# A mixture-of-experts layer: from eight experts over all rows to 23 gathered blocks, added back by accumulating indexed DMAs

**Trace summary.** The page is one execution under the profiler, slowest core; times in us unless marked ns, Lnnn a source line. Parts: engine busy times, 40 slices in busy tenths (PEclk is TensorE's granted clock), DMA queues, the critical chain, the costliest instruction groups (busy, mean ns, idle before and its releaser), DMA issues.

```text
span 1375.4 us, 21522 instructions
## 1 busy us (share of the span) xinstructions
PE 1340.6 (97%) x7664; PEld 1161.8 (84%) x7664; DVE 521.5 (38%) x1078; ACT 479.9 (35%) x972; POOL 293.2 (21%) x218
## 2 busy tenths in 40 slices
PE   5999999999999999999999999999999997899998
PEld 4898888888888888888889898989898986678886
DVE  6233333333333333434343424243433336743332
ACT  3333333333333333333333333323333334433332
POOL 3111111111111111111111111111111113344444
PEclk9999999999999999999999999999999999999999
DMA  4111111111111111110101111111111112012111
GB/s 185 39 43 43 43 42 42 42 42 42 42 42 42 42 42 42 41 34 26 35 33 42 42 42 42 42 42 42 42 42 42 42 42 85 0 39 77 40 45 62
DMA packets 16988, 63.11 MB, mean 46 GB/s; under 512 B 1728, under 2 KB 5824, under 8 KB 12608
## 3 DMA queue, kind: packets, MB, share of 16 engines
q1 hardware_dynamic: 16960, 62.74, 13.0%
HBM read 60.64 MB, written 2.10 MB: 46 GB/s over the span
## 4 chain that ended last, share of the span: by engine, by line
PE 82%; issue 8%; POOL 7%; DVE 1%; ACT 0%; DMA 0%; POOLq 0%; SPq 0%; ACTq 0%; DVEq 0%
PE ps_proj L738 13%; PE ps_proj L740 13%; PE ps_proj L739 13%; PE ps_vo L738 9%; PE ps_vo L739 9%; PE ps_vo L740 9%; POOL xs L343 6%; PE ps_o L816 4%; PE ps_s L768 4%; PE ps_o L821 4%; PE ps_kv L811 3%; PE ps_t L766 2%; POOL xs L334 1%; POOL yacc L331 1%; DMA xs<-x 0%
## 5 line engine op out<-in xcount | busy, mean ns | idle before, releaser
L738 PE MATMUL ps_proj<-xl,wh 128*128 128x512 f32 x768 | 324.5, 423 | 1.9 <-DVE xl L558 1.9
L740 PE MATMUL ps_proj<-xh,wl 128*128 128x512 f32 x768 | 302.4, 394 | 0.0
L739 PE MATMUL ps_proj<-xh,wh 128*128 128x512 f32 x768 | 300.1, 391 | 0.0
L389 ACT ACTIVATE kn<-ps_t,cst 128x128 f32<-128x128 f32 x252 | 92.8, 368 | 516.8 <-PE ps_t L766 516.7
L601 DVE TENSOR_TENSOR pm<-ps_s,cst 128x128 f32<-128x128 f32 x252 | 73.4, 291 | 374.3 <-PE ps_s L768 374.3
L298 POOL TENSOR_TENSOR sqacc<-sqacc,sq 128x512 f32<-128x512 f32 x64 | 82.7, 1293 | 537.0 <-ACT sq L373 537.0
L310 POOL TENSOR_TENSOR qdT<-qT,cst 128x512 f32<-128x512 f32 x64 | 97.5, 1524 | 404.1 <-ACT qT L421 216.9
L738 PE MATMUL ps_vo<-wl,xh 128*128 128x256 f32 (+1 forms) x576 | 181.0, 314 | 2.5 <-DVE wl L563 2.5
L740 PEld LDWEIGHTS ps_proj<-xh,wl 128*128 128x128 f32 x768 | 144.5, 188 | 34.2
L740 PE MATMUL ps_vo<-wh,xl 128*128 128x256 f32 (+1 forms) x576 | 171.2, 297 | 0.0
L739 PE MATMUL ps_vo<-wh,xh 128*128 128x256 f32 (+1 forms) x576 | 170.7, 296 | 0.0
(11 more groups left out here) (120 smaller groups left out, 2045.0 us busy)
## 6 DMA issues: line engine op xcount, KB each, us to landing
raw<-weights SPq DMA_DIRECT2D x34, 1280.0 KB, 5.8
raw<-experts SPq DMA_DIRECT2D x7, 1024.0 KB, 6.7
cst<-head_consts SPq DMA_DIRECT2D x32, 129.5 KB, 2.1
xs<-x SPq DMA_DIRECT2D x8, 256.0 KB, 5.6
v<-b_exp SPq DMA_DIRECT2D x8, 256.0 KB, 3.5
out<-xs SPq DMA_DIRECT2D x8, 256.0 KB, 2.0
qT<-w_gate SPq DMA_DIRECT2D x1, 256.0 KB
tri_sb<-tri SPq DMA_DIRECT2D x1, 32.0 KB
```

Of the source, the lines that this page charges most:

```text
L389: nc.scalar.activation(kn[:, :], pst[:, 0:HD], ACT.Copy, scale=cst[prev][:, KD:KD + 1]).then_inc(kn_ready, 1)
L738: nc.tensor.matmul(ps, stat[0], mov[1], start=first, stop=False)
L739: nc.tensor.matmul(ps, stat[0], mov[0], start=False, stop=False)
L740: return nc.tensor.matmul(ps, stat[1], mov[0], start=False, stop=last)
```

**Timings so far.**

- time, median of 3 runs: 1377.3 us (1376.63 to 1377.3)
- span of the profiled execution: 1375.4 us
- TensorE matmul, busy: 1340.6 us (97%)
- VectorE, busy: 521.5 us (38%)
- ScalarE, busy: 479.9 us (35%)
- GpSimd, busy: 293.2 us (21%)
- DMA, mean over the span: 46 GB/s

**Task.**

```python
def _L0_ffn_ref(x, W_gate, b_gate, W_e, b_e):       # 8 experts, TOP_K = 2
    logits = x @ W_gate + b_gate
    _, top_idx = jax.lax.top_k(logits, TOP_K)
    y_all = jax.nn.relu(jnp.einsum('bsd,edh->bseh', x, W_e) + b_e)
    y = jnp.take_along_axis(y_all, top_idx[..., None], axis=2)
    return y.mean(axis=2)
x = x + _L0_attn_ref(_layernorm(x, axis=-1), ...)
x = x + _L0_ffn_ref(_layernorm(x, axis=-1), ...)
```

**Change tried.** Each token goes only through its two experts. The routing is computed per pair of tiles; small matmuls count, for each token, its place among the rows of its expert. GpSimd scatters each normalised row (with its token number in an extra column) by an indirect DMA to two places of a DRAM buffer `sorted_rows`, with 1024 rows for each expert, blanked during the head loop. Then 23 blocks of 128 rows are read back: the first block of each expert, and 15 more from a table made on the chip (2 x 1024 / 128 + 8 - 1 = 23). Each block is transposed, split, multiplied by its expert, biased and halved after the relu. The residual rows are stored to the output first; then each block's 128 rows are added to their tokens' output rows by an indirect DMA that accumulates, issued by GpSimd after the one before has landed. Blank rows go to 128 extra output rows. All experts' split weights stay in SBUF, in the space that the heads' buffers leave, and all of GpSimd's scaling of `yacc` goes to ScalarE. The logits are plain float32 matmuls rather than three float32r ones.

```diff
...
+PEELED = HEADS - 2
+REGION = TOKENS
+BLOCKS = TOP_K * TOKENS // P + EXPERTS - 1
+FIXED = EXPERTS
+MOVED = BLOCKS - FIXED
+BLANK = 3
+ROWS = BLANK * P * (PEELED - FIRST)
+WALK = [2, 0, 1, 7, 6, 3, 4, 5]
+XW = HID + 16
+ARENA = 16512
...
+                    if g.reg is not None:
+                        row = g.times(BLANK * P, -FIRST * BLANK * P)
+                        sp.dma_start(sorted_rows[bass.ds(row, BLANK * P), :], blank).then_inc(blanked, 16)
...
+            def load_block(b):
+                j = b % 3
+                if b >= FIXED:
+                    row = sp.value_load(row_of[0:1, b - FIXED:b - FIXED + 1], min_val=0, max_val=ROWS - P)
+                    e = sp.value_load(expert_of[0:1, b - FIXED:b - FIXED + 1], min_val=0, max_val=EXPERTS - 1)
+                else:
+                    row, e = WALK[b] * REGION, WALK[b]
+                if b >= 3:
+                    sp.wait_ge(bt_done, b - 2)
+                    sp.wait_ge(bl_ready, b - 2)
+                sp.dma_start(xblk[j], sorted_rows[bass.ds(row, P), :]).then_inc(xblk_in[j], 16)
+                if b >= 3:
+                    sp.wait_ge(z_ready, b - 2)
+                sp.dma_start(bias[j], b_exp[bass.ds(e, 1), :].broadcast_to([P, HID])).then_inc(bias_in[j], 16)
+            def base_out(t):
+                sp.wait_ge(x2_ready, t + 1)
+                sp.dma_start(out[t * P:(t + 1) * P, :], xs[:, t, :]).then_inc(out_based, 16)
+            sp.dma_start(out[TOKENS:TOKENS + P, :], blank[0:P, 0:HID]).then_inc(out_based, 16)
+            for i in range(1, 4):
+                load_expert(i)
+            for t in range(4):
+                base_out(t)
+            load_expert(4)
+            for t in range(4, TILES):
+                base_out(t)
+            load_expert(5)
+            sp.wait_ge(scattered, 16 * TOP_K * TILES)
+            for b in range(3):
+                load_block(b)
+            load_expert(6)
+            for b in range(3, BLOCKS):
+                if b == 6:
+                    load_expert(7)
+                if b == FIXED:
+                    sp.wait_ge(table_ready, 2)
+                load_block(b)
+            sp.wait_ge(out_based, 16 * (TILES + 1))
...
+            def expert_lo(i, c):
+                e, k = WALK[i], RAW[i]
+                pool.wait_ge(ex_hi, HC * i + c + 1)
+                nc.gpsimd.tensor_tensor(el[:, e, c, :], raw[k][:, c, 0:HID], eh[:, e, c, :].bitcast(F32),
+                                        ALU.subtract).then_inc(ex_lo_pool, 1)
             for t in range(TILES):
-                if t < SCALED:
-                    pool.wait_ge(y_scaled, t + 1)
-                else:
-                    pool.wait_ge(rs_ready, 1)
-                    nc.gpsimd.tensor_scalar(yacc[:, t, :], yacc[:, t, :], rs[:, t:t + 1], None,
-                                            ALU.mult).then_inc(y_scaled, 1)
-                    pool.wait_ge(y_scaled, t + 1)
-                nc.gpsimd.tensor_tensor(xs[:, t, :], xs[:, t, :], yacc[:, t, :], ALU.add).then_inc(y_based, 1)
-            for n in range(EXPERTS * TILES):
-                t = n % TILES
-                pool.wait_ge(relu_ready, n + 1)
-                if n >= TILES:
-                    pool.wait_ge(f_added, n - TILES + 1)
-                else:
-                    pool.wait_ge(xn_ready, TILES + t + 1)
-                nc.gpsimd.tensor_tensor(xs[:, t, :], xs[:, t, :], relu[n % 2][:, :], ALU.add).then_inc(f_added, 1)
+                pool.wait_ge(y_scaled, t + 1)
+                nc.gpsimd.tensor_tensor(xs[:, t, :], xs[:, t, :], yacc[:, t, 0:HID], ALU.add).then_inc(y_based, 1)
+                if t >= 2:
+                    expert_lo(BY_POOL[(t - 2) // HC], (t - 2) % HC)
+            for c in range(2, HC):
+                expert_lo(BY_POOL[1], c)
+            pool.wait_ge(blanked, 16 * (PEELED - FIRST))
+            pool.wait_ge(numbered, 1)
+            for t in range(TILES):
+                if t % G2 == 0:
+                    pool.wait_ge(idx_ready, t // G2 + 1)
+                for k in range(TOP_K):
+                    nc.gpsimd.indirect_dma_start(sorted_rows[:, :], bass.IndirectOffsetOnAxis(ap=idx[:, t, k:k + 1], axis=0),
+                                                 yacc[:, t, :], None).then_inc(scattered, 16)
+            for c in range(HC):
+                expert_lo(BY_POOL[2], c)
+            pool.wait_ge(out_based, 16 * (TILES + 1))
+            for b in range(BLOCKS):
+                pool.wait_ge(relu_ready, b + 1)
+                if b >= 1:
+                    pool.wait_ge(out_added, 16 * b)
+                nc.gpsimd.indirect_dma_start(out[:, :], bass.IndirectOffsetOnAxis(ap=ids[:, b:b + 1], axis=0),
+                                             y[b % 3], None, compute_op=ALU.add).then_inc(out_added, 16)
+            pool.wait_ge(out_added, 16 * BLOCKS)
...
+            def block_hi(b):
+                act.wait_ge(bt_done, b + 1)
+                if b >= 2:
+                    act.wait_ge(f_done, b - 1)
+                nc.scalar.activation(bh[b % 2][:, :, :], ps_o[b % 2][:, :].rearrange("p (c i) -> p c i", i=P),
+                                     ACT.Copy).then_inc(bh_ready, 1)
+            def halve(b):
+                act.wait_ge(z_ready, b + 1)
+                if b >= 3:
+                    act.wait_ge(out_added, 16 * (b - 2))
+                nc.scalar.activation(y[b % 3], z[b % 2][:, :], ACT.Relu, scale=1.0 / TOP_K).then_inc(relu_ready, 1)
+            block_hi(0)
+            block_hi(1)
+            for b in range(BLOCKS):
+                if b + 2 < BLOCKS:
+                    block_hi(b + 2)
+                halve(b)
...
+            def choose(m):
+                square = [P, G2, EXPERTS, EXPERTS]
+                dve.wait_ge(logit_done, G2 * (m + 1))
+                for i in range(G2):
+                    t = m * G2 + i
...
+                link(nc.vector.tensor_reduce(rank[:, :, :], more[:, :, :, :], AX_X, ALU.add))
+                link(nc.vector.tensor_scalar(sel[:, m * G2:(m + 1) * G2, :], rank[:, :, :], TOP_K - 0.5, None, ALU.is_lt))
+                for t in range(m * G2, (m + 1) * G2):
+                    link(nc.vector.tensor_tensor(cum[:, t + 1, :], cum[:, t, :], sel[:, t, :], ALU.add))
+                nc.vector.sem_inc(sel_ready, 1)
+            def place(m):
+                tiles = slice(m * G2, (m + 1) * G2)
+                dve.wait_ge(place_done, m + 1)
+                at_slot = ps_t[:, PLACE + m * G2 * EXPERTS:PLACE + (m + 1) * G2 * EXPERTS]
+                link(nc.vector.tensor_tensor(slot[:, :, :], at_slot.rearrange("p (a b) -> p a b", a=G2),
+                                             sel[:, tiles, :], ALU.mult))
+                link(nc.vector.tensor_reduce(total[:, :], slot[:, :, :], AX_X, ALU.add))
+                link(nc.vector.tensor_reduce(idx[:, tiles, 1], slot[:, :, :], AX_X, ALU.max))
+                nc.vector.tensor_tensor(idx[:, tiles, 0], total[:, :], idx[:, tiles, 1], ALU.subtract).then_inc(idx_ready, 1)
...
+            def block_lo(b):
+                dve.wait_ge(bh_ready, b + 1)
+                link(nc.vector.tensor_copy(ids[:, b:b + 1], xblk[b % 3][:, HID:HID + 1]))
+                nc.vector.tensor_tensor(bl[b % 2][:, :, :], ps_o[b % 2][:, :].rearrange("p (c i) -> p c i", i=P),
+                                        bh[b % 2][:, :, :].bitcast(F32), ALU.subtract).then_inc(bl_ready, 1)
+            def add_bias(b):
+                dve.wait_ge(bias_in[b % 3], 16 * (b // 3 + 1))
+                dve.wait_ge(f_done, b + 1)
+                if b >= 2:
+                    dve.wait_ge(relu_ready, b - 1)
+                nc.vector.tensor_tensor(z[b % 2][:, :], ps_out[b % 4][:, :], bias[b % 3], ALU.add).then_inc(z_ready, 1)
...
+            block_lo(0)
+            table()
+            block_lo(1)
+            for b in range(BLOCKS):
+                if b + 2 < BLOCKS:
+                    block_lo(b + 2)
+                add_bias(b)
+                if b < 3:
+                    for c in range(HC):
+                        expert_lo(5 + b, c)
...
+            def logits(t):
                 if t == 0:
-                    pe.wait_ge(w_lo[e % 2], expert_splits(e))
-                if e == 0:
-                    pe.wait_ge(xl_ready, TILES + t + 1)
-                if n < 4:
-                    pe.wait_ge(x2_ready, TILES - 3 + n)
+                    pe.wait_ge(small_in, 3 * 16)
+                    pe.wait_ge(pm_ready, HEADS * TILES)
+                pe.wait_ge(xT_ready, t + 1)
+                for c in range(HC):
+                    last = nc.tensor.matmul(ps_s[:, EXPERTS * t:EXPERTS * (t + 1)], xT[t % 2][:, c, :], wg[:, c, :],
+                                            start=c == 0, stop=c == HC - 1)
+                last.then_inc(logit_done, 1)
+            def places(m):
+                pe.wait_ge(sel_ready, m + 1)
+                if m == 0:
+                    pe.wait_ge(consts_made, 1)
+                for t in range(m * G2, (m + 1) * G2):
```

(126 more changed lines are left out.)

406 lines of the change are left out of this document (195 added, 211 removed).

**Outcome.** The kernel now needs 0.95% more time.

The changed kernel takes 1390.39 us (median of 4 runs, 1389.56 to 1392.03) where the kernel before takes 1376.97: a ratio of 1.0095, 95% interval 1.0081 to 1.0109. It is 0.95% slower, about 13 us.

The account below looks back on a forecast made before the run. The prediction took the chain of accumulating DMAs, one at a time, as the bound: 1215 + 4 for the first result + 23 x 5 = 1334 us, and 2 us between span and time, 1336 us; 8 in 10 within 1302 to 1388 us.

Parts of the forecast that it names:

- Work freed on TensorE: 98 us: Expert stage: 64 tiles at 2.75 us (176 us) become 23 blocks at 3.4 us (78 us), 98 us less.
- The chain of accumulates, not TensorE, sets the end: Kernel's end: accumulating DMAs go one at a time, some 5 us each against TensorE's 3.4 us per block.
- 5 us for an accumulate: Each accumulating DMA: twice the 2.0 us store landing plus a GpSimd descriptor pass of 1.3 us, some 5 us.
- An even chain: Accumulates at the kernel's end: 23 links of 5 us each, all taken as equal.
- First block's matmuls at 1215 us, first accumulate at 1219: Start of the blocks: matmuls at 1215 us, 24 us later than before, after routing, scatter and reload; first result 4 us later.
- 4 us for VectorE's part of it: Routing before the blocks: some fourteen small VectorE operations for each pair of tiles, put at 4 us.
- Break-even at 6.8 us for an accumulate: Chain at the end: change gains nothing near 6.8 us per accumulate; 8 us would make 1405 us; slower had chance 0.21.

**Why the prediction was wrong.**

The main cause: the changed kernel ends with 23 accumulating indexed DMAs, each issued after the one before has landed, 5.57 us from issue to issue, and the first is issued only at 1246 us. From there to the end it is 142 us (1387.9 - 1246.1), although TensorE has only 81.5 us of work in it; before, the expert stage ended at 1369 us and the kernel at 1375.4. With the order ahead of the blocks changed and the chain left alone, the kernel took 1371.7 us, 0.48% less than the kernel before; with stores in place of the accumulates 1356.6; with two chains in two buffers, not summed, 1363.4; with a third of the blocks' matmuls 1389.6, as much as with all of them.

Point by point:

- *Work freed on TensorE: 98 us.* Somewhat too much, and the time did not follow it. In the expert stage its busy time went from 174.3 us (1191 to 1369 us) to 91.3 us (9.7 and 81.5, from 1233 us on), 83 less.
- *The chain of accumulates, not TensorE, sets the end.* Right: with stores in its place the time fell by 34 us, while leaving out two thirds of the blocks' matmuls changed nothing.
- *5 us for an accumulate.* Too low by a tenth. The estimate had two landings of a plain store (2.0 us each) and one pass of GpSimd (1.3), which is 5.3 and was rounded to 5; a link measured 5.57: 1.56 us of descriptors, 3.3 us until it has landed and 0.71 us until GpSimd issues again, a part that the estimate did not have. Over 23 links that is 13 us, half of it from the rounding.
- *An even chain.* The sum had 23 equal links. Up to 1301 us they were not: together about 10 us longer (138 us from the first issue to the last landing, 22 x 5.57 + 4.8 = 127 for equal links). Some 3 us of that is ScalarE's order: 12.1 us lie between the third and the fourth issue, since the fourth block's relu stood behind a 1 MB load of weights and the split of that expert. The other 7 are accumulates that landed after up to 8.4 us instead of 4.8, next to the loads of weights and blocks. With the split put behind block 4 the kernel took 1385.6 us, and 8.9 us were left between these two issues, 8.2 of them the third accumulate.
- *First block's matmuls at 1215 us, first accumulate at 1219.* This is the step that failed most: 1238 and 1246 us, 23 us late at the matmuls and 4 more at the first result. The forecast let four scatters follow the last pair of tiles, as if the other twelve were done by then. In GpSimd's order all 16 came behind its additions and eight splits, each of which waits for ScalarE, so they ran from 1210.0 to 1230.3 us though the first pair's places were there at 1178.7. And a pair of tiles took 12 to 12.6 us of norm, transposes, logits, ranking and places, since each step stood behind the pair before. The forecast had 4 us for VectorE's part of it, as work and without these waits; the last pair's norm factors, which stand behind the ranking of the pair before, came at 1201.7 us where the kernel before has them at 1189.2. With the order of three engines changed (and one load of weights moved) the first accumulate came at 1230.9 us and the time fell by 19 us. Moving GpSimd's additions alone gave 5.7 us. Of the 27 us, 12 remain with the new order: from the last scatter's issue to the first accumulate it is 17 us in either kernel (1229.3 to 1246.1 us, 1214.0 to 1230.9), for its landing, the block's load, transposes, split, matmuls, bias and relu.
- *Break-even at 6.8 us for an accumulate.* It followed from the start. With a first issue at 1246.1 us it is (1375.4 - 1246.1) / 23 = 5.62 us, and the links are 5.57: the late start took away the whole gain, and the longer first links and the end behind the last landing made the loss. The start's 27 us are twice the loss (12.5 us of span); the links' 13 alone would have made it about even. To the start the forecast gave a fixed value and no rival.

The prediction was 54 us too early at the end (1334 for 1388 us of span): 27 from the start, 13 from the links, 10 from the longer first links, and 4 behind the last landing.

The Trainium skill, DMA: Bandwidth & Descriptors, section "Anatomy of one DMA — SWDGE (gpsimd) path", gives a DMA from GpSimd a fixed cost of about 2.0 us, most of it the confirmation of the write. The plain indexed store here fits that roughly: 1.75 us behind its 0.96 us of descriptors; the accumulate, 3.3 us behind its 1.56, takes longer. The same page, "Rules for kernel authors", says that nothing protects the bytes between an accumulate's read and its write, so a second one to the same rows has to wait for the first. No run here let two accumulates to the same rows be under way together. That they can run side by side in two buffers is what the two chains show; the eight that add up the two buffers at the end ran side by side too, on separate rows of one.

What stays open: how much of the 12 us per pair TensorE's clock costs. The trace gives an estimate. The first pair's logits took 1.84 us for both tiles at a granted clock of 1.00 of the full one; after the waits for ranking had begun, the clock was 0.50, its lower level, and each later tile took 1.87 us. With the transposes (eight took 1.04 us, then four 1.09 to 1.12) that makes about 3 of the 12 us. No run held the clock up in that stretch. Open too is whether the loads make an accumulate slow or only go with it: no run took the 1 MB loads away.

**What to carry to other kernels.**

Work that shrinks on the busiest engine buys time only if what replaces it can start as early: read, for each queue in order, what stands ahead of the first step of the new path, since the order of small steps on three engines cost 15 us here, more than the mis-sized link (13). A chain of transfers that wait for each other costs landing plus descriptors plus the issuer's turn-round (5.57 us here), times its length; cutting it into two chains with buffers of their own took 27 us off, of which adding the two buffers up gave 16 back. When one limit is lifted, look for the next just below: the chain at 5.6 us a block hid the load order at 4.4, and with that turned round a block took 3.6 to 3.8, at 3.6 with TensorE busy 38.3 of 40 us and the DMA engines 98%.

**What the runs showed of the hardware.**

- An indexed DMA of 128 rows of 2 KB to DRAM takes GpSimd 0.96 us and lands 2.7 us after issue; with accumulation it is 1.56 and 4.6 to 5.0 us, from 1300 us on. For 64 rows with accumulation it is 1.41 and 3.7: halving the rows takes a tenth off the descriptors and a quarter off the landing.
- Beside a 1 MB load of weights an accumulate landed after 8.4 us, and after 8.2 in the kernel with the later split.
- Plain scatters without waits between them follow each other every 1.27 us, 0.97 of work and 0.30 of issue.
- Two accumulates under way in two buffers land after 5.6 to 6.2 us each (medians), not twice 4.8.
- With a third of the blocks' matmuls, TensorE's granted clock over the stage fell from 0.81 to 0.55 of the full one, with no effect on the time.
